# Scan stage of a state-space block: five of sixteen input products on GpSimd, read from a buffer of 369 columns a half, and the D product beside the spreads of step 3

**Profiler page.** How to read it: one execution, slowest core, us unless ns; L and a number is a source line. 1 busy time by engine, 2 the same in 40 slices (tenths; PEclk the granted TensorE clock), 3 DMA queues, 4 the chain that set the end, 5 groups by cost and what they waited for, 6 DMA issues and landing times.

```text
span 965.2 us, 11633 instructions
## 1 busy us (share of the span) xinstructions
PE 773.8 (80%) x3741; PEld 294.0 (30%) x3741; DVE 766.1 (79%) x1115; ACT 494.7 (51%) x1071; POOL 556.5 (58%) x375
## 2 busy tenths in 40 slices
PE   7886455579799999678888987798888888888795
PEld 4443232257434344211211211121211111114463
DVE  1236899989644536799999999999999999995476
ACT  1347230226365656755555556565655555553652
POOL 0021298656511000178999999989999999881200
PEclk9998586659899999865666567756667667659898
DMA  9210000000000000110101101101011011000001
GB/s 388 87 65 1 1 0 0 0 1 3 1 1 1 2 1 1 43 30 22 48 15 34 45 7 44 31 18 48 21 28 48 13 36 46 3 0 1 0 1 48
DMA packets 19931, 28.47 MB, mean 29 GB/s; under 512 B 9759, under 2 KB 18975, under 8 KB 19103
## 3 DMA queue, kind: packets, MB, share of 16 engines
q1 hardware_dynamic: 19871, 27.73, 9.5%
HBM read 13.02 MB, written 1.13 MB: 15 GB/s over the span
## 4 chain that ended last, share of the span: by engine, by line
PE 42%; DVE 31%; issue 13%; ACT 8%; POOL 3%; SPq 1%; DMA 1%; DVEq 0%; POOLq 0%; ACTq 0%
DVE pair_arrays L1949 11%; PE PS L830 6%; DVE pair_arrays L1931 6%; PE PS L800 6%; PE PS L639 5%; PE PS L473 3%; DVE pair_arrays L1680 3%; PE PS L812 3%; ACT token_weights L990 3%; ACT pair_arrays L990 2%; DVE big L1694 2%; PE PS L932 2%; POOL pair_arrays L1511 2%; PE PS L576 1%; SPq L445 1%
## 5 line engine op out<-in xcount | busy, mean ns | idle before, releaser
L1949 DVE TENSOR_TENSOR_SCAN pair_arrays<-PS,pair_arrays 128x369 f32<-128x369 f32 (+1 forms) x384 | 332.2, 907 | 7.7 <-ACT PS L990 7.7
L1511 POOL TENSOR_TENSOR pair_arrays<-pair_arrays 128x736 f32<-128x736 f32 x192 | 309.3, 1621 | 35.4 <-DVE pair_arrays L1949 34.1
L990 ACT ACTIVATE PS<-PS,A_negative 128x368 f32<-128x368 f32 x384 | 191.6, 538 | 110.7 <-PE PS L812 110.3
L830 PE MATMUL PS<-pair_arrays,weights 128*32 128x368 f32 x768 | 134.1, 738 | 1.0 <-POOL pair_arrays L1511 1.0
L1931 DVE TENSOR_TENSOR pair_arrays<-pair_arrays,PS 128x736 f32<-128x736 f32 x144 | 129.1, 897 | 4.7 <-PE PS L800 4.5
L800 PE MATMUL PS<-spread_rows,token_weights 96*128 96x368 bf16 x192 | 66.3, 439 | 36.3 <-DVE pair_arrays L1931 22.6
L1519 POOL TENSOR_TENSOR pair_arrays<-pair_arrays,token_weights 128x736 f32<-128x736 f32 x48 | 84.0, 1750 | 18.9 <-DVE big L1905 18.9
L800 PE MATMUL PS<-pair_arrays,token_weights 96*128 96x368 bf16 x192 | 69.0, 456 | 25.8 <-DVE pair_arrays L1931 19.3
L1413 POOL TENSOR_TENSOR big<-pair_arrays 128x1104 f32<-128x1104 f32 (+12 forms) x21 | 49.1, 2351 | 68.9 <-DVE pair_arrays L1665 39.5
L533 PE MATMUL PS<-big,weights 128*128 128x368 f32 (+12 forms) x126 | 54.0, 591 | 33.6 <-DVE big L1694 32.5
L812 PE MATMUL PS<-pair_arrays,token_weights 96*128 96x368 bf16 x192 | 69.0, 454 | 8.6 <-DVE pair_arrays L1949 7.5
(11 more groups left out here) (208 smaller groups left out, 1148.0 us busy)
## 6 DMA issues: line engine op xcount, KB each, us to landing
big<-in_x SPq DMA_DIRECT2D x4, 2048.0 KB, 17.4
spread_rows<-pair_arrays SPq DMA_DIRECT2D x96, 46.0 KB, 1.9
pair_arrays<-pair_arrays SPq DMA_DIRECT2D x96, 46.0 KB, 1.9
spread_rows<-big SPq DMA_DIRECT2D x48, 46.0 KB, 1.9
pair_arrays<-big SPq DMA_DIRECT2D x48, 46.0 KB, 1.9
weights<-in_wts SPq DMA_DIRECT2D x1, 2171.5 KB, 17.8
big<-in_wexp SPq DMA_DIRECT2D x1, 1536.0 KB, 6.7
out_h<-big SPq DMA_DIRECT2D x8, 128.0 KB
```

The source lines that it names most:

```text
L830: last = nc.tensor.matmul(PS[r:r + DB, seg % 2, 0:G], w("ysel")[:, (i // 2) * DB:(i // 2 + 1) * DB], hcbuf[t % NRING][:, h, :], start=Fals ...
L990: return nc.scalar.activation(o, i, fn, **kw)
L1511: nc.gpsimd.tensor_tensor(hcbuf[t % NRING], hbuf[t % NRING], c4(seg).unsqueeze(1).to_broadcast([128, 2, G]), ALU.mult).then_inc(s("hc_read ...
L1949: nc.vector.tensor_tensor_scan(hwide[t % NRING][:, h, c:GC], PS[:, 4 + 2 * (t % 2) + h, c:GC], bwide[t % NRING][:, h, c:GC], 0.0, ALU.mult ...
```

**Timings so far.**

- median of 3 runs: 967.84 us
- the profiled execution: its own time: 967.05 us
- its span in the profile: 965.2 us
- TensorE matmuls busy: 773.8 us (80%)
- VectorE busy: 766.1 us (79%)
- ScalarE busy: 494.7 us (51%)
- GpSimd busy: 556.5 us (58%)
- mean granted TensorE clock: 0.756 of full speed

**Reference program.**

```python
def step(h, t):
    dt_t, B_t, C_t, u_t = t
    h = h * jnp.exp(dt_t[:, :, None] * A) + (dt_t * u_t)[:, :, None] * B_t[:, None, :]
    y = jnp.einsum('bds,bs->bd', h, C_t)
    return (h, y)
h0 = jnp.zeros((Bsz, D_INNER, D_STATE), x.dtype)
_, ys = jax.lax.scan(step, h0, xs)
y = ys.transpose(1, 0, 2) + u * D
y = y * jax.nn.silu(z)
```

**Modification.** Five steps of each segment (3, 6, 9, 12 and 15) are shared in place of four (3, 7, 11 and 15). TensorE spreads the input of the next shared step in the place of a shared step's own one, ScalarE copies it there, and GpSimd makes the input product ahead of its output product of three steps earlier. The order of the spreads, and the counts to wait for, are worked out from lists. The copy goes to a buffer of 2 x 369 columns, of which columns 1 to 368 of each half are used, and it becomes the first operand of GpSimd's product. TensorE issues the D product of a segment after the spreads of its step 3; before, it came just ahead of the first sum into y, two matmul groups later (in the pass of step 4).

```diff
--- before.py
+++ after.py
@@ -211,17 +211,30 @@
         rest = [[m[:, (NJ + i) * G:(NJ + i + 1) * G] for i in range(2)]
                 for m in (P1.rearrange("p a t -> p (a t)"), last_array)]
 
-        moved = Wt[:, 1024:1024 + 2 * G].rearrange("p (h t) -> p h t", h=2)
-        order = (3, 0, 1, 2)
+        moved = Wt[:, 1024:1024 + 2 * GC].rearrange("p (h t) -> p h t", h=2)[:, :, 1:GC]
+        SHARED = [t for t in range(NSEG * NSTEP) if t % 16 in (3, 6, 9, 12, 15)]
+        nth_shared = {t: n for n, t in enumerate(SHARED)}
 
         def shared(t):
-            return t % 4 == 3
+            return t in nth_shared
+
+        def shared_after(t):
+            n = nth_shared[t] + 1
+            return SHARED[n] if n < len(SHARED) else None
+
+        SPREADS = [SHARED[0]]
+        for t_ in range(NSEG * NSTEP):
+            if not shared(t_):
+                SPREADS.append(t_)
+            elif shared_after(t_) is not None:
+                SPREADS.append(shared_after(t_))
+        place = {t: n for n, t in enumerate(SPREADS)}
 
         def inputs_to(t):
-            return t - t % 4 + order.index(t % 4) + 1
+            return place[t] + 1
 
         def own_to(t):
-            return t + 1 - (t + 1) // 4
+            return t + 1 - sum(u <= t for u in SHARED)
 
         def high(a):
             return a.bitcast(BF16).rearrange("p (t two) -> p t two", two=2)[:, :, 1]
@@ -788,14 +801,14 @@
             def spread_input(t):
 
                 seg, i = t // NSTEP, t % NSTEP
-                if i == 3:
+                if all(SPREADS[m] // NSTEP < seg for m in range(place[t])):
                     pe.wait_ge(s(f"stack_in{seg % 2}"), STACKED * (seg // 2 + 1))
-                if t % 4 == 0:
-                    pe.wait_ge(s("x_moved"), t // 4 + 1)
-                elif t % 4 < 3:
-                    pe.wait_ge(s("b_used"), own_to(t - 1))
-                elif t > 3:
-                    pe.wait_ge(s("b_used"), own_to(t - 5))
+                if place[t]:
+                    earlier = SPREADS[place[t] - 1]
+                    if shared(earlier):
+                        pe.wait_ge(s("x_moved"), nth_shared[earlier] + 1)
+                    else:
+                        pe.wait_ge(s("b_used"), own_to(earlier))
                 for h in range(2):
                     last = nc.tensor.matmul(PS[:, 2 + h, 0:G], pick[:, (i // 2) * 128:(i // 2 + 1) * 128],
                                             high(stack[seg % 2][1][0:3 * DB, 2 * (i % 2) + h]), start=True, stop=True)
@@ -822,8 +835,6 @@
             def add_y(t):
 
                 seg, i = t // NSTEP, t % NSTEP
-                if i == 0:
-                    start_y(seg)
                 pe.wait_ge(s("hc_ready"), t + 1)
                 for h in range(2):
                     r = DB * (2 * (i % 2) + h)
@@ -832,13 +843,15 @@
                                             skip_group_check=True)
                 last.then_inc(s("y_added"), 1)
 
-            spread_input(3)
+            spread_input(SHARED[0])
             for t in range(NSEG * NSTEP):
                 if not shared(t):
                     spread_input(t)
-                elif t + 4 < NSEG * NSTEP:
-                    spread_input(t + 4)
+                elif shared_after(t) is not None:
+                    spread_input(shared_after(t))
                 spread_step(t)
+                if t % NSTEP == 3:
+                    start_y(t // NSTEP)
                 if t % 2 == 0 and t >= 4:
                     add_y(t - 4)
                     add_y(t - 3)
@@ -1307,8 +1320,8 @@
             def move_input(t):
 
                 act.wait_ge(s("x_spread"), inputs_to(t))
-                if t >= 4:
-                    act.wait_ge(s("bx_ready"), t // 4)
+                if nth_shared[t]:
+                    act.wait_ge(s("bx_ready"), nth_shared[t])
                 f(moved, PS[:, 2:4, 0:G], ACT.Copy).then_inc(s("x_moved"), 1)
 
             def carry_on(t):
@@ -1324,12 +1337,12 @@
                 act.wait_ge(s("scanned"), 2 * (t - NRING + 1))
                 f(bwide[t % NRING][:, :, 0], carry[:, b * DS + 2 * i:b * DS + 2 * i + 2], ACT.Copy).then_inc(s("carry_put"), 1)
 
-            move_input(3)
+            move_input(SHARED[0])
             for t in range(NSEG * NSTEP):
                 if t >= B * NSTEP:
                     put_carry(t)
-                if shared(t) and t + 4 < NSEG * NSTEP:
-                    move_input(t + 4)
+                if shared(t) and shared_after(t) is not None:
+                    move_input(shared_after(t))
                 decay(t)
                 if 1 <= t <= CARRIED:
                     carry_on(t - 1)
@@ -1513,10 +1526,10 @@
 
             def input_term(t):
 
-                pool.wait_ge(s("x_moved"), t // 4 + 1)
+                pool.wait_ge(s("x_moved"), nth_shared[t] + 1)
                 if t >= NRING:
                     pool.wait_ge(s("scanned"), 2 * (t - NRING + 1))
-                nc.gpsimd.tensor_tensor(bx[t % NRING], b4(t // NSTEP).unsqueeze(1).to_broadcast([128, 2, G]), moved,
+                nc.gpsimd.tensor_tensor(bx[t % NRING], moved, b4(t // NSTEP).unsqueeze(1).to_broadcast([128, 2, G]),
                                         ALU.mult).then_inc(s("bx_ready"), 1)
 
             def split_first(seg):
@@ -1543,7 +1556,7 @@
             pool.wait_ge(s("dt_ready"), NG)
             pool.wait_ge(s("b_ev"), NPAIR * NG)
             for t in range(NSEG * NSTEP):
-                if t % 4 == 0:
+                if shared(t + 3):
                     input_term(t + 3)
                 output_term(t)
                 if t % NSTEP == 0 and t // NSTEP < NSEG - 1:
@@ -1936,7 +1949,7 @@
                 b, k = seg % B, seg // B
                 if h == 0:
                     if shared(t):
-                        dve.wait_ge(s("bx_ready"), t // 4 + 1)
+                        dve.wait_ge(s("bx_ready"), nth_shared[t] + 1)
                     else:
                         dve.wait_ge(s("b_used"), own_to(t))
                     if t >= NRING:
```

**Forecast.** VectorE and GpSimd, both nearly full in the scan stage, were taken to bound the kernel. One product less on VectorE, with small terms for copies and the D product, gave 967.8 - 6, about 962 us, between 956.5 and 968.5.

**After the run.** Slower: a run takes 0.79% more time than it did.

The changed kernel takes 974.25 us (median of 5 runs, 971.17 to 978.46) against 967.84 us (5 runs, 966.12 to 968.37); the ratio is 1.0079, with a 95% interval of 1.0057 to 1.0101. It is slower by 0.8%, 6.4 us, where 6 us less were forecast. The profiled execution has a span of 976.6 us (965.2 before); it was the longest of the five, so the two profiles lie further apart than the medians.

The account below looks back on a forecast made before the run.

Parts of the forecast that it names:

- VectorE and GpSimd bound the stage: Scan stage: both engines nearly full; after the change VectorE takes 37.1 us a segment, GpSimd 36.6, or 36.0 with faster products.
- The strongest way to slower: GpSimd, loaded to 98%, lags after the splits, TensorE waits, decays come late: 37.8 us a segment, 970.5 us; slower 0.16.
- One product less saves VectorE 0.47 us a segment: VectorE's pace-setting path: a shared step takes 1.99 us against 2.46; 5.6 us in twelve segments, up to 10 without ScalarE waits.
- GpSimd's input product comes down to 1.62 us: GpSimd: new operand order and 369-column buffer may bring 1.75 us to the output product's 1.62, keeping a segment at 36.0.
- ScalarE's twelve more copies: ScalarE: little of the added copying waits on the path; VectorE waited 7.4 us for decays, two more counted.
- The D product at step 3: TensorE: moving the D product to step 3 was to give tenths of a microsecond.

**Why the prediction was wrong.**

**The main cause of the measured 974.25 us: TensorE's sums into y stood ahead of an input spread that VectorE needed next, and behind step 6 those sums waited for a late product of GpSimd.** A shared step is one whose product with B GpSimd makes in place of VectorE. TensorE issues the sums of two steps after the spreads of every even step. The input spread of a shared step goes out in the place of that step's own, and VectorE, which has no product to make there, needs the following step's spread one product sooner. With shared steps at odd places (3, 7, 11, 15) no sums stood in between; the change put two of five at even places (6 and 12). With nothing changed but those sums moved behind the next spreads, the kernel took 959.59 us, and VectorE's wait for the spreads fell from 19.8 to 0.4 us in the 430 us from 440 to 870 of the trace. Over the whole launch of the changed kernel it waited 21.2 us for them, 14.0 at step 6 and 5.2 at step 12. With four shared steps only, the kernel took 983.78 us at even places and 960.93 at odd ones: the place does it, not the number.

The times before and after were 967.84 and 974.25 us; the forecast was 962, from 956.5 to 968.5, with 0.66 for faster. Step by step:

- *VectorE and GpSimd bound the stage, so the engine totals of a segment (37.1 and 36.0 to 36.6 us) set the time.* This is the step that failed. VectorE was busy 402.25 us of the 430 in the changed kernel, where it had been 418.03, and GpSimd 400.69: a third list set the pace at two places of a segment. Between VectorE's own products of steps 5 and 7, the stretch over step 6, 6.05 us went by, where the kernel before took 4.60 for the stretch in the same part of the segment and the forecast counted 4.46. The prediction never asked what TensorE had between the two spreads when the shared step moved from odd to even.
- *The strongest way to slower: GpSimd falls behind after the splits, TensorE waits in its order for the output products, the decays come late, 970.5 us.* Half right, and taken for the unlikely case (0.16 for slower in all). GpSimd did fall behind: at step 6 of the tenth segment the sums waited 1.02 us for its output product of step 3, which came behind the splits and the newly placed input product. Where that product was in time, the sums did little harm there: the last segment, without splits, took 4.54 us over step 6, and in the kernel with a second copy buffer VectorE waited only 0.11 us in that segment, with sums of 1.46 us at the low clock. But VectorE waited for the input spreads (19.8 us) and not for the decays (6.7), and the load wasn't enough by itself: with the same load and the sums moved, the kernel took 959.59 us. So the loss behind step 6 took both, the order and the late product; behind step 12 the order was enough, 0.52 us a segment at the low clock. How much of the lateness comes from the splits and how much from the new place of the input product stays open: making GpSimd's output product first, meant to tell, led into another limit (1003.79 us).
- *One product less saves VectorE 0.47 us a segment, 5.6 us in all.* Too high as a net gain even without the loss. With the order mended, five products took 959.59 us, against 960.93 with four at odd places: 1.3 us apart, and the intervals against the kernel before (0.9909 to 0.9961 and 0.9924 to 0.9961) overlap, so no gain of the fifth product is shown. In that mended kernel the stretch over step 6 is still 4.89 us long.
- *GpSimd's input product comes down to 1.62 us.* Right (1.75 to 1.62), but no time of the kernel could be tied to it.
- *ScalarE's twelve more copies cost about two microseconds of waits.* In the changed kernel nothing was added: VectorE's wait for the decays was 6.7 us where it had been 7.4. With the sums moved, five copies a segment show their price: ScalarE's copies wait 10.2 us for GpSimd's input products, and VectorE 11.9 us for the decays that stand behind them, against 4.2 with four shared steps at odd places. These 7.7 us more are above the 5.6 that the fifth product was to save, though no run removed this wait alone.
- *The D product at step 3 gives tenths of a microsecond.* Far too small. Moved alone it took the kernel to 962.45 us from a median of 966.68 in the same comparison (ratio 0.9953). It had stood in one row of ten matmuls, 2.75 us, ahead of the spread of step 5, and cost up to 1.0 us a segment. It is a part of why the changed kernel isn't slower still: the loss at steps 6 and 12, 14.7 us by the run with the sums moved, is larger than the 6.4 us measured.

The spread did not overtake the sums: the one for step 7 began at 781.28 us, behind sums that had waited 1.02 us, though what it needed itself, the copy, was done at 779.17. The Trainium skill states the rule in "PSUM — Partial Sum Buffer", section "Engine vs sequencer instructions": matmuls start and complete in program order. The trace agrees, by the times just given.

TensorE's clock bears on the size of the loss, but it is not its cause. The rows below are the windows of 440 to 870 us, where the number after POOL's count is the granted clock as a share of 2.4 GHz; first the changed kernel:

```profile
440.00:870.00 430.00, 363.78 (x1435) 85.01 (x1434) 402.25 (x489) 248.08 (x653) 400.69 (x274) 0.62 0.11 28
```

With GpSimd's output product first:

```profile
440.00:870.00 430.00, 310.36 (x1375) 75.46 (x1372) 381.60 (x464) 234.39 (x626) 380.24 (x261) 0.75 0.11 28
```

The slowest kernel of all (1003.79 us) had the higher clock, 0.75 against 0.62; the two fastest, with the sums moved and with four products at odd places, had 0.79 and 0.69 and ended 1.3 us apart. Behind step 6 the loss stands at the high level too: with the second copy buffer, the stretch took 5.77 us in a segment whose granted clock was 1.00. What the low level (1.2 GHz) adds shows in the stretch over step 12: 4.09 us in the two segments where the eight matmuls of the sums took 0.83 and 0.89 us, nearly all at the high level (2.4 GHz), and 4.73 to 4.74 in the others, where they took up to 1.46.

**What to carry to other kernels.**

When work moves between engines at new places of a loop, write down what a third, in-order engine issues between the two items that are now needed back to back; here the parity of four step numbers decided 22.9 us (983.78 against 960.93), and totals of busy time can't show it. Ask, too, what that third engine itself waits for there: a late product in front of the sums made most of the loss behind step 6. Read a group's "idle before" together with its length in each place of the loop: the mean hid one stretch a segment that grew by 1.45 us (from 4.60 to 6.05). When a change has several parts, the one taken for a trifle should be sized from the timeline as well: the D product's move was worth 4.5 us by its ratio, and no gain is shown for the fifth product, for which the change was made.

**What the runs showed that was not expected.**

- GpSimd's product of 128 x 736 elements took 1.75 us with the broadcast operand first and a copy without a gap between its halves, and 1.62 us with the copy, of 369 columns a half, first. Which of the two differences does it wasn't tried apart.
- Handing GpSimd's two products over in the other order cost 29.5 us against the changed kernel: the input product has to run ahead of the output product that waits for a scan, or ScalarE's copy, and the decay behind it, wait with it.
